# A half-size row broadcast in the upper half of a pair of eliminations

## The diff under test

The upper half's row is broadcast through a selector whose nonzero entries are one half, so that the PSUM row there holds half of the row. The sign factor is then (entry >= 0) - 0.5, made without anything from GpSimd; the pivot is this factor times the root, plus the halved entry. GpSimd no longer computes minus twice the root, and hands up the coefficient times -2 instead of -1. VectorE writes the selector `pick` once, ahead of the Gram matrix's copy. In a step the wait for the root moves from before VectorE's first instruction to before its third.

```diff
-        mtwo, mone = sb("mtwo", [128, 1]), sb("mone", [128, 1])
+        mtwo, pick = sb("mtwo", [128, 1]), sb("pick", [128, 128])
...
             def handed_up(k):
 
                 pool.wait_ge(s_rec, k + 1)
-                link(nc.gpsimd.tensor_tensor(shift[upper64, :], rec[lower, :], mhalf[lower, 0:1], ALU.pow))
-                nc.gpsimd.tensor_tensor(flip[upper64, :], shift[upper64, :], mtwo[upper64, :], ALU.mult).then_inc(s_root, 1)
+                nc.gpsimd.tensor_tensor(shift[upper64, :], rec[lower, :], mhalf[lower, 0:1], ALU.pow).then_inc(s_root, 1)
                 pool.wait_ge(s_root, k + 1)
                 pool.wait_ge(s_coef, k + 1)
-                nc.gpsimd.tensor_tensor(noted[upper64, :], coef[lower, :], mone[lower, :], ALU.mult).then_inc(s_noted, 1)
+                nc.gpsimd.tensor_tensor(noted[upper64, :], coef[lower, :], mtwo[lower, :], ALU.mult).then_inc(s_noted, 1)
                 pool.wait_ge(s_noted, k + 1)
...
-            pool.wait_ge(s_Z, 5)
+            pool.wait_ge(s_Z, 7)
             masked_column(0)
...
-            fill(mone[:, :], -1.0)
-            for t in (shift, flip, noted):
+            for t in (shift, noted):
                 fill(t[:, :], 0.0)
...
             def gram_copied():
 
                 dve.wait_ge(k_id, N_ID)
+                nc.vector.tensor_copy(pick[0:RD, :], ident[0:RD, :]).then_inc(s_Z, 1)
+                TS(pick[RD:2 * RD, :], ident[RD:2 * RD, :], 0.5, None, ALU.mult).then_inc(s_Z, 1)
                 dve.wait_ge(s_Gp, 1)
...
                 dve.wait_ge(s_row, k + 1)
-                wait(dve, s_root, k)
-                got_turned = lk.mark(TS(turned[:, :], pivots, 0.0, flip[:, :], ALU.is_ge, ALU.mult))
+                got_turned = lk.mark(TS(turned[:, :], pivots, 0.0, 0.5, ALU.is_ge, ALU.subtract))
                 wait(dve, s_noted, k)
                 dve.wait_ge(s_zm, k + 1)
                 got_c = lk.mark(STT(c[:, :], pivots, noted[:, :], zm[:, :], ALU.mult, ALU.add))
+                wait(dve, s_root, k)
                 lk.need(got_turned)
-                link(STT(apart[:, :], pivots, shift[:, :], turned[:, :], ALU.subtract, ALU.subtract))
+                link(STT(apart[:, :], turned[:, :], shift[:, :], pivots, ALU.mult, ALU.add))
...
-                    ins = mm(bank[7][own, cols], ident[own, at:at + 1].to_broadcast([RD, RD]), Z[own, cols], start=True, stop=True)
+                    ins = mm(bank[7][own, cols], pick[own, at:at + 1].to_broadcast([RD, RD]), Z[own, cols], start=True, stop=True)
```

More of the change, by code:

```diff
@@ L84, in adaln_block_then_rotation @@
     WK = NSK // WP
-    N_ID, N_FILL, N_STACK = 8, 16, 4
+    N_ID, N_FILL, N_STACK = 8, 14, 4
     VS, VO = 48, 16
@@ L172, in adaln_block_then_rotation @@
         Z = sb("Z", [128, 2 * RD])
-        zm, shift, flip, noted = (sb(n, [128, 1]) for n in ("zm", "shift", "flip", "noted"))
+        zm, shift, noted = (sb(n, [128, 1]) for n in ("zm", "shift", "noted"))
         turned, apart, rec = sb("turned", [128, 1]), sb("apart", [128, 1]), sb("rec", [128, 1])
@@ L316, in _ @@
             sp.dma_start(wfc2a[:, :, :], W_fc2[0:128 * FK, :].rearrange("(k p) n -> p k n", p=128)).then_inc(s_ldm, 16)
-            sp.wait_ge(k_fill, 10)
+            sp.wait_ge(k_fill, 8)
             for n in range(2):
@@ L320, in _ @@
             sp.dma_start(bfc2[:, :], b_fc2.rearrange("(a n) -> a n", a=1).to_broadcast([128, C])).then_inc(s_ldm, 16)
-            sp.wait_ge(k_fill, 11)
+            sp.wait_ge(k_fill, 9)
             sp.dma_start(wproj1[:, :], W_proj[0:C1, :]).then_inc(s_ldp, 16)
@@ L332, in _ @@
                          gd.to_broadcast([128, B * 2 * C])).then_inc(s_gld, 16)
-            sp.wait_ge(k_fill, 13)
+            sp.wait_ge(k_fill, 11)
             for i in range(RD - 1):
@@ L1537, in _ @@
             qkv(0)
-            pe.wait_ge(s_Z, 5)
+            pe.wait_ge(s_Z, 7)
             step_rows(0)
```

## The computation

```python
ada = silu(c) @ W_ada + b_ada
shift_msa, scale_msa, gate_msa, shift_mlp, scale_mlp, gate_mlp = split(ada, 6)
h = modulate(layernorm(x), shift_msa, scale_msa)
x = x + gate_msa * attention(h)          # 16 heads, 128 tokens, 16 batches, width 144
h = modulate(layernorm(x), shift_mlp, scale_mlp)
x = x + gate_mlp * (gelu(h @ W_fc1 + b_fc1) @ W_fc2 + b_fc2)
U, _ = qr(P)                             # 144 x 64
R = expm(A)                              # A skew, 64 x 64, one per batch
z = einsum('btn,nd->btd', x, U)
x = x + einsum('btd,nd->btn', einsum('btd,bde->bte', z, R) - z, U)
```

## The kernel as it stood

| what | value |
| --- | --- |
| time, median of 3 runs | 299.14 us (298.86 to 301.7) |
| the profiled execution's own time | 297.53 us |
| its span | 295.7 us |
| TensorE busy | 260.2 us, 88% of the span |
| VectorE busy | 195.9 us, 66% |
| ScalarE busy | 130.1 us, 44% |
| GpSimd busy | 121.2 us, 41% |
| chain that ended last | TensorE 73%, VectorE 11%, issue 8%, GpSimd 4%, ScalarE 2% |

### Profiler output for the unedited kernel

The page is one execution under the profiler, slowest core; times in us unless marked ns, Lnnn a source line. Parts: engine busy times, 40 slices in busy tenths (PEclk is TensorE's granted clock), DMA queues, the critical chain, the costliest instruction groups (busy, mean ns, idle before and its releaser), DMA issues.

```text
span 295.7 us, 9035 instructions
## 1 busy us (share of the span) xinstructions
PE 260.2 (88%) x3219; PEld 178.9 (60%) x3219; DVE 195.9 (66%) x772; ACT 130.1 (44%) x274; POOL 121.2 (41%) x363
## 2 busy tenths in 40 slices
PE   1799799998998998989969889898878699999994
PEld 1547444656666666657656566766645435675983
DVE  7225965897778987888766856676655575741642
ACT  2014344655664464656625446564253156242121
POOL 7511453654544453665523345252242587200000
PEclk9999999999999999999999999999797799999999
DMA  7935300000000000000000000000000000000014
GB/s 204 267 73 202 123 4 10 11 11 8 6 2 2 2 3 2 4 1 2 2 2 2 3 3 0 4 2 2 4 0 2 2 2 0 2 0 0 3 40 122
DMA packets 9605, 8.41 MB, mean 28 GB/s; under 512 B 1888, under 2 KB 9158, under 8 KB 9432
## 3 DMA queue, kind: packets, MB, share of 16 engines
q1 hardware_dynamic: 9204, 7.07, 8.4%
q10 hardware_dynamic: 356, 0.75, 0.9%
HBM read 6.37 MB, written 1.20 MB: 26 GB/s over the span
## 4 chain that ended last, share of the span: by engine, by line
PE 73%; DVE 11%; issue 8%; POOL 4%; ACT 2%; ACTq 1%; DVEq 0%; POOLq 0%
PE banks L1337 6%; PE banks L1380 6%; PE banks L1598 6%; PE banks L1368 5%; PE banks L1200 5%; PE banks L1396 4%; PE banks L1332 4%; PE banks L1582 4%; PE banks L1441 4%; PE banks L1333 3%; PE banks L1417 2%; PE banks L1406 2%; PE banks L1588 1%; PE banks L1600 1%; PE banks L1189 1%
## 5 line engine op out<-in xcount | busy, mean ns | idle before, releaser
L419 POOL TENSOR_TENSOR shift<-rec,mhalf 64x1 f32<-64x1 f32 x63 | 34.4, 545 | 94.8 <-DVE rec L911 94.6
L971 DVE TENSOR_REDUCE qstk<-banks 128x8 f32<-128x1024 f32 x32 | 39.1, 1221 | 4.5 <-PE banks L1368 4.3
L562 ACT ACTIVATE E<-banks 128x1024 f32<-128x1024 f32 x32 | 32.8, 1024 | 6.9 <-PE banks L1380 6.5
L905 DVE TENSOR_SCALAR turned<-banks,flip 128x1 f32<-128x1 f32 x64 | 13.6, 213 | 29.6 <-PE banks L1441 29.3
L1380 PEld LDWEIGHTS banks<-QM,KT 32*128 32x128 f32 x512 | 17.5, 187 | 14.9 <-issue 14.9
L1380 PE MATMUL banks<-QM,KT 32*128 32x128 f32 x512 | 23.6, 299 | 1.5 <-issue 1.5
L1368 PE MATMUL banks<-KT,QT 32*128 32x128 f32 x512 | 23.3, 295 | 1.3 <-DVE wskT L730 0.9
L1441 PE MATMUL banks<-Z,ident 64*64 64x65 f32 x256 | 21.0, 240 | 3.1 <-DVE Z L916 2.7
L1396 PE MATMUL banks<-E,V 128*32 128x128 f32 x512 | 21.4, 287 | 1.4 <-DVE tmp L922 0.7
L1368 PEld LDWEIGHTS banks<-KT,QT 32*128 32x128 f32 x512 | 17.3, 185 | 7.5 <-issue 7.5
L1441 PEld LDWEIGHTS banks<-Z,ident 64*64 64x64 f32 x256 | 12.9, 132 | 13.5 <-issue 8.1
(11 more groups left out here) (251 smaller groups left out, 561.6 us busy)
## 6 DMA issues: line engine op xcount, KB each, us to landing
gates<-gates_dram SPq DMA_DIRECT2D x1, 2304.0 KB, 8.6
x_all<-in_x_dram SPq DMA_DIRECT2D x4, 288.0 KB, 6.4
out_dram<-x_all SPq DMA_DIRECT2D x8, 144.0 KB, 2.0
wskew<-in_L_cond_W_dram SPq DMA_DIRECT2D x4, 283.5 KB
A<-v SPq DMA_DIRECT2D x63, 4.0 KB
wada<-in_L_cond_W_ada_dram ACTq DMA_DIRECT2D x1, 432.0 KB
wfc1a<-in_L_cond_W_fc_dram SPq DMA_DIRECT2D x1, 288.0 KB
wfc2a<-in_L_cond_W_fc_dram SPq DMA_DIRECT2D x1, 288.0 KB
```

Source lines behind the costliest of these rows:

```text
L419: link(nc.gpsimd.tensor_tensor(shift[upper64, :], rec[lower, :], mhalf[lower, 0:1], ALU.pow))
L562: nc.scalar.activation(E[:, g, :, :, :].rearrange("p r j t -> p r (j t)"), scored(g), ACT.Exp).then_inc(s_E, 1)
L971: nc.vector.tensor_reduce(qstk[b % 2][:, 8 * g:8 * g + 8, D:D + 1].rearrange("p (j r) a -> p r (j a)", r=4), scored(g).rearrange("p r (j m ...
```

## A guess before measuring

Bound mostly by TensorE's queue of attention work; 2.0 us of masked-column waits plus 0.5 us gone, a third perhaps swallowed, about 1.7 us less: 299.1 to 297.4 us, 8 times in 10 between 295.3 and 299.6.

## Timing with the edit

The edit saved 0.64% of the run time.

The changed kernel took 296.1 us (median of 22 runs, 292.7 to 298.97), the kernel before 297.99 us in 22 runs of its own (294.7 to 301.7); the three runs known ahead of the prediction had a median of 299.14 us. The ratio is 0.9936, with a 95% interval of 0.9908 to 0.9963: 0.64% faster, 1.9 us (1.1 to 2.7).

The account below looks back on a forecast made before the run.

Parts of the forecast that it names:

- What bounds the steps: In the 64 elimination steps: mostly TensorE's queue of attention work; VectorE idle 29.3 us before steps' first instructions; GpSimd has slack.
- The waits for the masked column: VectorE's visible waits for GpSimd's masked column, 2.0 us in 8 steps, 0.25 us each; nearly all expected to go.
- 0.5 us elsewhere: A few more steps early in the attention loop, where the chain runs through GpSimd, may give 0.26 us each.
- a third be swallowed: TensorE's queue behind may swallow a third of the 2.0 plus 0.5 us gained, leaving about 1.7 us.
- GpSimd's saving: 63 doubled roots removed from GpSimd, 15.2 us, not on the path as a whole; 0.26 us shorter where the chain runs there.
- VectorE's chain: In a step, no shorter: first operation stays 213 ns; the wait for GpSimd moves to the third, where long met.
- The selector's two writes: Two small added VectorE writes fall into its 2.2 us wait for the Gram products, so cost nothing.
- The absolute time: Whole kernel: about 1.7 us less, from 299.1 to 297.4 us.
- The way to the other side: VectorE's attention work falls behind; some TensorE waits grow 0.1 us in a third of 64 steps: 301 us; no separate chance.

## Review

### Why the prediction came out right in time, and where its steps were wrong

**The main cause.** The changed kernel took 0.9936 of the time before (0.9908 to 0.9963), 1.9 us less. GpSimd's way from a step's reciprocal to the next masked column, and to the clear of an attention column behind it, is 0.26 us shorter, and in six places of the loop something stood at the end of that way. There the gaps between two steps shrank by 0.36, 0.20, 0.27, 0.26, 0.25 and 0.26 us, 1.60 us in the traces. With the doubled root put back on GpSimd as dead work, and all else as changed, the kernel took 1.0012 of the time before (0.9981 to 1.0043), and all six gaps came back within 0.02 us.

**What bounds the steps: held.** The prediction took TensorE's queue as the bound of most steps and GpSimd's work as slack. VectorE's wait for TensorE's rows stayed (29.3 us before, 28.6 after), and putting the root back in the 57 of the 63 steps that don't lie ahead of five of those places moved the gaps there by only 0.09 us in sum, from 19.02 to 19.11.

**The waits for the masked column: the size held, the way to the time did not.** The prediction took the 2.0 us in eight waits as the gain, added 0.5 us elsewhere and let a third be swallowed. The waits did fall, to 0.4 us in one. But four of them, 0.28 us each in the kernel before, at 73, 94, 105 and 167 us of its span, were worth nothing: VectorE's reciprocal came up to 0.27 us earlier after the step, and the gap to the next reciprocal grew by as much (from that of step 17 to that of step 18 2.13 to 1.86 us, from 18 to 19 2.79 to 3.06), as TensorE's next rows came no sooner. Four of the six places that did pay are those in which TensorE's transposes of the query stack had waited for GpSimd's clear behind the masked column (45, 68, 111 and 135 us, 1.08 us of the 1.60); at 111 and 135 us VectorE had waited for the masked column too, 0.17 us each. The prediction spoke only of the noted coefficient and the masked column; the clear, the next operation on the same queue, was not in it. The remaining two, at 129 and 153 us, 0.52 us together, are waits of VectorE for GpSimd that TensorE was waiting behind. At 129 us it was not the masked column's wait that shrank: that is the one which is left. There VectorE's first operation had waited for the doubled root as well, and its second now comes 1.12 us behind the start of TensorE's row broadcast instead of 1.37. The kernel before, then the changed one:

```profile
128.87 0.22 DVE L905 TENSOR_SCALAR turned<-banks,flip 128x1 f32<-128x1 f32 x1 [0.16 <-POOL flip L420]
129.40 0.22 DVE L908 SCALAR_TENSOR_TENSOR c<-banks,noted,zm 128x1 f32<-128x1 f32 x1 [0.31 <-POOL zm L413]
```

```profile
129.84 0.22 DVE L907 SCALAR_TENSOR_TENSOR c<-banks,noted,zm 128x1 f32<-128x1 f32 x1 [0.35 <-POOL zm L413]
```

At 153 us TensorE's transposes of the next input wait until VectorE has read the PSUM bank that they write; that read is VectorE's second operation behind the step. They begin 0.10 us behind its end in both kernels, and TensorE stood idle ahead of them 1.44 us before and 1.18 us after:

```profile
155.19 0.30 PE L1318 MATMUL banks<-ident,xn 128*128 128x128 f32 x1 [1.44 <-issue]
```

```profile
155.11 0.30 PE L1318 MATMUL banks<-ident,xn 128*128 128x128 f32 x1 [1.18 <-issue]
```

So the sum of 1.7 us came near the measured 1.9 in part by luck: a term that was too large and one that was missing offset each other.

**GpSimd's saving: smaller than the operations removed.** The prediction named the doubled root's 15.2 us of GpSimd's time, mean 241 ns, though its sum did not use them. GpSimd's busy time fell by only 11.9 us (121.2 to 109.3), because some of those 241 ns were a wait that passed on to the next operation: the coefficient handed up took 184 to 188 ns in every step before, and up to 727 ns, mean 239, after. The kernel before, and then the changed kernel, during the same large VectorE operation:

```profile
128.03 0.68 DVE L786 SCALAR_TENSOR_TENSOR evenH<-N,eye 128x512 f32<-128x512 f32 x1
128.03 0.73 POOL L420 TENSOR_TENSOR flip<-shift,mtwo 64x1 f32<-64x1 f32 x1
```

```profile
128.73 0.68 DVE L786 SCALAR_TENSOR_TENSOR evenH<-N,eye 128x512 f32<-128x512 f32 x1
128.74 0.73 POOL L422 TENSOR_TENSOR noted<-coef,mtwo 64x1 f32<-64x1 f32 x1
```

A GpSimd operation of 0.19 us lasts 0.73 us, until VectorE's is over, be it the doubled root or the coefficient; the GpSimd operation ends 0.05 to 0.06 us behind VectorE's, which has two inputs in SBUF. The Trainium skill, page "SBUF — State Buffer", section "Who interferes with whom", says that a VectorE instruction with two SBUF inputs contends with a GpSimd instruction that reads SBUF. The trace agrees.

**VectorE's chain: no shorter, as said, but for two reasons that cancel.** The prediction had the first operation at 213 ns as before, and the moved wait as free because it is long met by then. Both were wrong. The operation takes 153 ns with its one half as a constant in the instruction, and 212 with the half read from a tile. The wait for the root, though the second operation's wait for the coefficient already covers it, stands directly ahead of another wait between VectorE's second and third operation, and the third starts 0.18 us after the second instead of 0.13. With this one wait dropped it is 0.13 again, and the first operation to the reciprocal takes 0.45 us, against 0.50 before and 0.51 changed. That is a gain which the change left lying: the steps of a kernel without the wait are about 0.06 us shorter where VectorE bounds them (2.13 against 2.20 us from step 13 to 14). Its time, 0.9896 of the kernel before, can't be told from the 0.9894 of the changed kernel beside it.

**The selector's two writes: free, as said.** VectorE's wait for the Gram products shrank from 2.2 to 1.0 us around them, and the first step began no later (19.7 us of the span, 20.2 before).

**The absolute time** missed low: 296.1 us against 297.4. Most of this is the value it started from: the prediction counted down from 299.14 us, the median of three runs, while 22 runs of the same kernel had 297.99.

**The way to the other side**, attention work falling behind on VectorE, did not show. From step 1 on, where the clock did not fall, no gap between two steps grew for good.

**What stays open.** The 1.60 us are read from gaps of single traces. The measured 1.9 us (1.1 to 2.7) leaves 0.3 us, or as much as 1.1, that no trace places. No run moved the clear alone, so that it, and not the masked column just ahead of it, paid in the four places is read from where TensorE stood. And what the clock took or gave isn't separated: of the 22 runs of the changed kernel most had a mean granted clock of 0.964, while of the 22 of the kernel before it is known for the profiled one alone (0.981).

### What to carry to other kernels

An operation taken from an engine with much slack paid only where that engine's queue had something behind it that another engine waited for last, so follow the queue past the step's own results: by the traces two thirds of the gain came from an unrelated clear that stood next in GpSimd's program. A wait listed in the profile is worth time only if what follows it is not held by a third engine, as four of the eight here were; look at the next gap too. And a wait that another one already covers still took its place between two operations of a tight chain (0.05 us here), so drop it where the program's order allows.

### What the runs showed of the hardware

The granted clock differs between executions of one program by more than the change is worth. In the loop of all but one of the eight profiles it falls once or more to half, 1.2 GHz, for some 3 to 7 us each time, at places that differ: the gap from step 61 to 62 took 5.11 us in the kernel before and 3.57 in the changed one, while that from 29 to 30 took 3.45 and 4.67. Behind the loop, where TensorE's work thins out (busy 5.34 of the 8 us from 217 us in the kernel before), it fell in every trace, but not equally. The kernel before, then the one with the root kept in all steps, from 225 to 232 us (us, then busy time and instructions of TensorE, weight loads, VectorE, ScalarE and GpSimd, granted clock, DMA):

```profile
225.00:232.00 7.00, 4.77 (x36) 2.65 (x34) 3.89 (x15) 2.57 (x8) 0.98 (x2) 0.89 0.00 0
```

```profile
225.00:232.00 7.00, 4.78 (x29) 3.06 (x32) 2.72 (x12) 1.88 (x6) 1.67 (x3) 0.50 0.01 4
```

The changed kernel shows 0.50 there too, which looks like a price of the change beside the kernel before. The kernel with the root put back has GpSimd's old work and the same 0.50, and its gaps are those of before, so this is no doing of the shorter way. Of 35 more runs of the kernel before only two had the mean granted clock of its profiled execution, 0.981, and the others 0.958 to 0.976. The start varies as well: the third step began 30.0 us into the span of the kernel before and 27.0 us into that of the kernel with the root kept in six steps. Gaps between like events, with those left out in which the clock fell, resolved 0.05 us, where the times of twelve runs against 35 left an interval of about 0.6%.
